# A new order of the pieces on all five engines, a rebuilt prologue, and products on a constant tile

**Profiler page.** The page is one execution under the profiler, slowest core; times in us unless marked ns, Lnnn a source line. Parts: engine busy times, 40 slices in busy tenths (PEclk is TensorE's granted clock), DMA queues, the critical chain, the costliest instruction groups (busy, mean ns, idle before and its releaser), DMA issues. The chain is left out here.

```text
span 1294.5 us, 20372 instructions
## 1 busy us (share of the span) xinstructions
PE 1195.2 (92%) x6790; PEld 738.0 (57%) x6790; DVE 968.8 (75%) x3018; ACT 701.0 (54%) x1412; POOL 284.7 (22%) x346
## 2 busy tenths in 40 slices
PE   3999999999999999999999999999999999999764
PEld 1445665656656565665656565565656656666542
DVE  3657496978879686887979788797868788795534
ACT  1245566483736647383754737375573837466422
POOL 3102130403131130313123021312303131222210
PEclk9999999999999999999999999999999999999887
DMA  8640513524251342525144252414325141400000
GB/s 203 146 67 25 99 50 50 107 34 86 58 87 50 58 99 34 98 49 84 50 62 95 34 114 41 76 50 66 90 38 119 34 74 42 82 2 1 9 9 9
DMA packets 42920, 83.38 MB, mean 64 GB/s; under 512 B 7104, under 2 KB 7744, under 8 KB 42688
## 3 DMA queue, kind: packets, MB, share of 16 engines
q1 hardware_dynamic: 38208, 65.31, 24.5%
q0 software_dynamic: 4608, 16.78, 7.7%
HBM read 77.60 MB, written 20.97 MB: 76 GB/s over the span
## 5 line engine op out<-in xcount | busy, mean ns | idle before, releaser
L1047 DVE CUSTOM_DVE_ANT_0 ring<-ring,barred 128x512 f32<-128x512 f32 x512 | 346.2, 705 | 69.2 <-PE ring L662 60.1
L889 ACT ACTIVATE probs<-ring 128x512 f32<-128x512 f32 x512 | 277.9, 597 | 134.1 <-PE ring L680 132.7
L662 PE MATMUL ring<-k_pack,q_pack 65*128 65x512 f32 x512 | 251.5, 540 | 44.1 <-DVE maxima L1047 35.3
L678 PE MATMUL ring<-q_pack,k_pack 66*128 66x512 f32 x512 | 245.1, 524 | 3.8 <-DMA q_pack<-shift 2.5
L680 PE MATMUL ring<-barred,ident 128*128 128x512 bf16 x512 | 204.4, 399 | 0.0
L1255 POOL TENSOR_TENSOR spread_mid<-moments_mid,eps_tile 128x4 f32<-128x4 f32 x64 | 13.5, 211 | 672.2 <-DVE moments_mid L1065 672.2
L662 PEld LDWEIGHTS ring<-k_pack,q_pack 65*128 65x128 f32 x512 | 99.9, 199 | 105.1 <-DVE maxima L1047 54.0
L960 ACT ACTIVATE agg_T<-B_bank 128x512 f32<-128x512 f32 x64 | 38.2, 596 | 192.7 <-PE B_bank L783 192.7
L695 PE MATMUL C_bank<-probs,values 128*32 128x512 f32 x1024 | 123.8, 602 | 0.0
L678 PEld LDWEIGHTS ring<-q_pack,k_pack 66*128 66x128 f32 x512 | 101.2, 198 | 34.2 <-ACT probs L889 13.6
L680 PEld LDWEIGHTS ring<-barred,ident 128*128 128x128 bf16 x512 | 50.5, 99 | 109.2 <-issue 95.2
(11 more groups left out here) (140 smaller groups left out, 2112.7 us busy)
## 6 DMA issues: line engine op xcount, KB each, us to landing
q_pack<-bounce SPq DMA_DIRECT2D x128, 128.0 KB, 3.9
k_pack<-bounce SPq DMA_DIRECT2D x128, 128.0 KB, 5.6
codes<-adj POOLq DMA_DIRECT2D x16, 512.0 KB, 5.3
codesT<-adjT POOLq DMA_DIRECT2D x16, 512.0 KB, 5.2
x_turned<-xT SPq DMA_DIRECT2D x16, 256.0 KB, 3.1
bounce<-q_hi SPq DMA_DIRECT2D x16, 256.0 KB, 3.1
bounce<-q_lo SPq DMA_DIRECT2D x16, 256.0 KB, 3.3
bounce<-k_hi SPq DMA_DIRECT2D x16, 256.0 KB, 3.5
```

Source lines behind the costliest of these rows:

```text
L662: nc.tensor.matmul(bank_of(g, "S", n)[:, :], q_pack[0:ONE_ROW + 1, h, t * P:(t + 1) * P], k_pack[0:ONE_ROW + 1, h, :], start=True, stop=Tr ...
L678: nc.tensor.matmul(bank_of(g, "T", n)[:, :], k_pack[:, h, kt * P:(kt + 1) * P], q_pack[:, h, :], start=True, stop=False)
L889: nc.scalar.activation(probs[slot % 4][:, j, :], bank_of(g, "T", n)[:, :], ACT.Exp, scale=SCALE).then_inc(exped, 1)
L1047: nc.vector.tensor_tensor_reduce(out=bank, in0=bank, in1=barred[p][:, n % TILES, :], scale=1.0, scalar=-3e38, op0=ALU.add, op1=ALU.max, ac ...
```

**Starting point.**

| | before |
|---|---|
| time, median of 3 runs | 1299.09 us (1297.57 to 1299.68) |
| profiled execution, its own time | 1296.46 us |
| span of its profile | 1294.5 us |
| TensorE matmul busy | 1195.2 us (92%) |
| VectorE, ScalarE, GpSimd busy | 968.8 (75%), 701.0 (54%), 284.7 us (22%) |
| mean granted TensorE clock | 0.97 |

**Reference program.**

```python
allowed = (adj > 0) | (swapaxes(adj, 1, 2) > 0) | eye
q, k, v = heads(split(x @ Wqkv.T + bqkv, 3))              # 8 heads of 16
attn = softmax(where(allowed, (q * scale) @ k.T, -inf))
y = layernorm(x + (attn @ v) @ Wo.T + bo) * g + b         # then relu(y @ W1.T) @ W2.T, residual, layernorm
x = layernorm(x + y)
e = leaky_relu(el[:, :, None] + er[:, None, :]); x = layernorm(x + softmax(where(adj > 0, e, NEG_BIG)) @ h)
x = layernorm(x + sum((adj == r) @ x @ weight[r] for r in 1..4) + bias)
conv(x) = x @ w_root + b + ((adj == 1).T @ x / deg) @ w_rel
x = layernorm(x + elu(conv2(elu(conv1(x)))))
```

**Change tried.** All tables (ramp, steady, drain) of all engines are written anew; below are the steady ones of VectorE and GpSimd. The steady tables hold the same pieces. In VectorE's, `late.apply.1` (four scalings of resid_late) stands before `late.rel_mask.2` and `.3` where it stood right behind `.3`; the boundary of the table is also shifted. The prologue loads the vectors and the first four weight blocks first and the rest later, projects the first graph's q, k and v into three banks, has ScalarE's first activation table loaded ahead, writes q and k (high and low parts) twice each to DRAM in the layout of the packs, so that a pack is one DMA of 64 partitions in place of four of 16 (for every graph), and folds weights and bias rows later, inside the first graph. `keep_busy` issues products of a constant tile, or of a mask tile, whose result nothing reads: 6, 14 and 10 in the prologue, and 12, 26, 18 and 10 at four places of the last two graphs.

```diff
+BUSY = {('late', 'turn_h1', 0, 14): 12, ('late', 'agg', 0, 15): 26, ('late', 'turn_y3', 0, 15): 18, ('late', 'turn_h1', 0, 15): 10}
+WARM_UP = (6, 14, 10)
+HI_PARTS, LO_PARTS = ((0, 1), (0, 2)), ((2, 3), (1, 3))
...
-for _n, _w in (("q", P), ("k", P), ("v", P), ("o", P), ("ff1", DFF), ("ff2", DFF), ("gat", P), ("gatT", P),
-               ("rel", RELS * P), ("root1", P), ("near1", P), ("root2", P), ("near2", P), ("ident", P)):
+for _n, _w in (("q", P), ("k", P), ("v", P), ("ident", P), ("o", P), ("ff1", DFF), ("ff2", DFF), ("gat", P), ("gatT", P),
+               ("rel", RELS * P), ("root1", P), ("near1", P), ("root2", P), ("near2", P)):
...
 DVE_ORDER = order("""
-    attn.S.11@1 late.resid.0@3 attn.S.12@1 attn.S.13@1 attn.S.14@1 attn.S.15@1 next.proj.1@0 late.stats.0@3
-    late.moments.0@3 attn.S.16@1 attn.S.17@1 late.apply.0@3 late.degree.0@3 late.low.0@3 mid.resid.1@2 mid.stats.1@2
-    mid.moments.1@2 attn.S.18@1 attn.S.19@1 mid.apply.1@2 attn.S.20@1 attn.S.21@1 late.root.0@3 late.pre.0@3
-    mid.stats.2@2 attn.S.22@1 late.elu.0@3 mid.moments.2@2 attn.S.23@1 attn.S.24@1 mid.apply.2@2 attn.S.25@1
-    late.part.0@3 attn.S.26@1 attn.S.27@1 late.part.1@3 mid.gat_max.0@2 mid.gat_max.1@2 attn.S.28@1 mid.gat_max.2@2
-    mid.gat_max.3@2 attn.S.29@1 mid.gat_top.0@2 attn.S.30@1 attn.S.31@1 next.barred.0@0 late.rel_mask.0 late.is_one.0
-    late.rel_mask.1 late.root.1@3 late.pre.1@3 late.elu.1@3 next.barred.1@0 late.resid.1@3 mid.gat_inv.0@2
-    attn.no_edge.0@1 late.stats.1@3 mid.resid.3@2 mid.stats.3@2 mid.moments.3@2 mid.apply.3@2 late.moments.1@3
-    mid.low.0@2 next.barred.2@0 attn.S.0 attn.S.1 mid.ctx.0 late.rel_mask.2 attn.S.2 attn.S.3 attn.S.4 late.rel_mask.3
-    late.apply.1@3 attn.S.5 mid.resid.0 mid.stats.0 mid.moments.0 attn.S.6 attn.S.7 mid.apply.0 attn.S.8 attn.S.9
-    next.proj.0 attn.S.10
+    mid.apply.0@2 next.proj.0@0 attn.S.10@1 attn.S.11@1 attn.S.12@1 late.resid.0@3 late.stats.0@3 attn.S.13@1
+    late.moments.0@3 attn.S.14@1 attn.S.15@1 next.proj.1@0 late.apply.0@3 attn.S.16@1 late.low.0@3 attn.S.17@1
+    mid.resid.1@2 mid.stats.1@2 mid.moments.1@2 attn.S.18@1 late.degree.0@3 attn.S.19@1 mid.apply.1@2 attn.S.20@1
+    attn.S.21@1 late.root.0@3 late.pre.0@3 mid.stats.2@2 attn.S.22@1 late.elu.0@3 mid.moments.2@2 attn.S.23@1
+    attn.S.24@1 mid.apply.2@2 attn.S.25@1 late.part.0@3 attn.S.26@1 attn.S.27@1 late.part.1@3 mid.gat_max.0@2
+    mid.gat_max.1@2 mid.gat_max.2@2 attn.S.28@1 mid.gat_max.3@2 attn.S.29@1 mid.gat_top.0@2 attn.S.30@1 late.root.1@3
+    attn.S.31@1 late.pre.1@3 next.barred.0@0 mid.gat_inv.0@2 next.barred.1@0 late.elu.1@3 late.rel_mask.0
+    late.rel_mask.1 late.resid.1@3 late.stats.1@3 late.is_one.0 mid.resid.3@2 mid.stats.3@2 mid.moments.3@2
+    next.barred.2@0 attn.no_edge.0@1 mid.apply.3@2 late.moments.1@3 mid.low.0@2 attn.S.0 attn.S.1 mid.ctx.0
+    late.apply.1@3 attn.S.2 late.rel_mask.2 late.rel_mask.3 attn.S.3 attn.S.4 attn.S.5 mid.resid.0 mid.stats.0
+    attn.S.6 mid.moments.0 attn.S.7 attn.S.8 attn.S.9
 """)
...
 POOL_ORDER = order("""
-    mid.y2.0@3 mid.rstd.0@2 mid.x1.0@2 late.rstd.0@3 mid.rstd.1@2 mid.y1.0@2 mid.rstd.2@2 mid.rstd.3@2 late.rstd.1@3
-    next.adj.0 next.adj.1 mid.x.0
+    next.adj.0 next.adj.1 mid.x.0 mid.y2.0@2 mid.rstd.0 mid.x1.0 late.rstd.0 mid.rstd.1 mid.y1.0 mid.rstd.2 mid.rstd.3
+    late.rstd.1
 """)
...
+        def proj_bank(g, n):
+
+            return (C_bank[:, :], B[0], B[1])[n] if first(g) else C_bank[:, :]
...
-            qkv = W_COLS["v"][1]
-            sp.dma_start(wts[:, 0:qkv], weights[:, 0:qkv]).then_inc(qkv_in, 16)
+            early = W_COLS["ident"][1]
+            sp.dma_start(cols[:, :], vec_cols).then_inc(qkv_in, 16)
+            sp.dma_start(wts[:, 0:early], weights[:, 0:early]).then_inc(qkv_in, 16)
             sp.dma_start(x_turned[:, :], xT[0]).then_inc(xT_loaded, 16)
-            sp.dma_start(cols[:, :], vec_cols).then_inc(qkv_in, 16)
-            sp.dma_start(rows[:, :, :].rearrange("p a b -> p (a b)"),
-                         vec_rows.partition_broadcast(P)).then_inc(rows_in, 16)
-            sp.dma_start(wts[:, qkv:], weights[:, qkv:]).then_inc(weights_in, 16)
...
-                    for s, src in ((qk_hi, (q_hi, k_hi)[n]), (qk_lo, (q_lo, k_lo)[n])):
-                        sp.wait_ge(s, g * 2 + (n + 1))
-                        sp.dma_start(bounce[p][2 * n + (s is qk_lo)], src[:, :].bitcast(F32)).then_inc(bounced, 16)
+                    sp.wait_ge(qk_hi, g * 2 + (n + 1))
+                    for part in HI_PARTS[n]:
+                        sp.dma_start(bounce[p][n, :, part], (q_hi, k_hi)[n][:, :].bitcast(F32)).then_inc(bounced, 16)
+                    sp.wait_ge(qk_lo, g * 2 + (n + 1))
+                    for part in LO_PARTS[n]:
+                        sp.dma_start(bounce[p][n, :, part], (q_lo, k_lo)[n][:, :].bitcast(F32)).then_inc(bounced, 16)
                 if what == "pack":
-                    alone(sp, bounced, g * 64 + 64)
+                    alone(sp, bounced, g * 128 + 128)
                     if not first(g):
                         sp.wait_ge(shifted, g * 32 + (16 * (n + 1) - 32))
-                    for dst, parts in ((q_pack, (0, 0, 1, 1)), (k_pack, (2, 3, 2, 3))):
-                        for b, part in enumerate(parts):
-                            src = bounce[p][part].rearrange("(h d) n -> d h n", h=HEADS)
-                            sp.dma_start(dst[b * HEAD:(b + 1) * HEAD, n * GROUP:(n + 1) * GROUP, :].bitcast(F32),
-                                         src[:, n * GROUP:(n + 1) * GROUP, :]).then_inc(packed[n], 16)
+                    for dst, src in ((q_pack, bounce[p][0]), (k_pack, bounce[p][1])):
+                        sp.dma_start(dst[0:PACK, n * GROUP:(n + 1) * GROUP, :].bitcast(F32),
+                                     src[n * GROUP:(n + 1) * GROUP].rearrange("h b d n -> (b d) h n")
+                                     ).then_inc(packed[n], 16)
...
+            sp.dma_start(wts[:, early:], weights[:, early:]).then_inc(weights_in, 16)
+            sp.dma_start(rows[:, :, :].rearrange("p a b -> p (a b)"),
+                         vec_rows.partition_broadcast(P)).then_inc(rows_in, 16)
...
+            def keep_busy(src, count):
+                for _ in range(count):
+                    nc.tensor.matmul(ring[0][:, :], src[:, 0:P], src[:, 0:NODES], start=True, stop=True)
...
+                if (role, what, n, g) in BUSY:
+                    keep_busy(barred[1][:, 0, :], BUSY[role, what, n, g])
...
+            pe.wait_ge(warm_in, 1)
+            keep_busy(probs[3][:, 0, :].bitcast(BF16), WARM_UP[0])
             pe.wait_ge(qkv_in, 32)
             for n in range(3):
                 project(0, n)
-
-            pe.wait_ge(weights_in, 16)
-            pe.wait_ge(gat_a_ready, 2)
-            nc.tensor.matmul(A[0][:, 0:P], bv_right, w("o"), start=True, stop=True)
-            nc.tensor.matmul(A[1][:, 0:P], w("gatT"), a_right, start=True, stop=True)
-            nc.tensor.matmul(A[1][:, P:P + 1], w("gatT"), col("a_l"), start=True, stop=True).then_inc(gat_w_psum, 1)
-            pe.wait_ge(dve_consts, 4)
-            pe.wait_ge(gat_w_ready, 1)
+            pe.wait_ge(dve_consts, 2)
+            keep_busy(probs[3][:, 0, :].bitcast(BF16), WARM_UP[1])
+            pe.wait_ge(bounced, 128)
+            keep_busy(probs[3][:, 0, :].bitcast(BF16), WARM_UP[2])
             steps(pe, PE_PROGRAM, piece)
...
+            act.wait_ge(pool_consts, 3)
+            nc.scalar.activation(act_first[:, :], minus_one[:, :], ACT.Exp)
```

More of the change, by code:

```diff
@@ L108 @@
[L108 to L112, removed]
@@ new lines @@
+    attn.T.9@14 mid.y1.0@13 late.part.1@12 attn.T.10@14 mid.h.0@13 mid.leaky.0@13 mid.leaky.1@13 mid.h.1@13
+    attn.T.11@14 mid.leaky.2@13 mid.leaky.3@13 late.near.1@12 mid.gat_top.0@13 attn.T.12@14 attn.T.13@14
+    mid.gat_exp.0@13 mid.gat_exp.1@13 mid.gat_exp.2@13 mid.gat_exp.3@13 attn.M.1@14 attn.T.14@14 attn.T.15@14
+    late.elu.1@12 mid.gat_turn.0@13 mid.gat_turn.1@13 mid.gat_turn.2@13 mid.gat_turn.3@13 attn.T.16@14 attn.T.17@14
+    attn.T.18@14 attn.T.19@14 attn.T.20@14 attn.T.21@14 attn.T.22@14 attn.T.23@14 attn.T.24@14 attn.C.0@14
@@ L235 @@
+    mid.gat_turn.3@15 mid.high.0@15 late.agg.0@15 late.agg.1@15 late.agg.2@15 late.agg.3@15 late.degree.0@15
+    late.high.0@15 late.y3.0@15 late.near.0@15 late.elu.0@15 late.part.0@15 late.part.1@15 late.h1.0@15 late.near.1@15
+    late.elu.1@15
 """)
@@ L260 @@
-    attn.S.22@1 attn.S.23@1 mid.stats.2@0 mid.moments.2@0 attn.S.24@1 attn.S.25@1 mid.apply.2@0 attn.S.26@1
-    attn.S.27@1 attn.S.28@1 mid.gat_max.0@0 mid.gat_max.1@0 mid.gat_max.2@0 mid.gat_max.3@0 mid.gat_top.0@0
-    attn.S.29@1 attn.S.30@1 attn.S.31@1 attn.no_edge.0@1 late.is_one.0@0 mid.gat_inv.0@0 mid.resid.3@0 mid.stats.3@0
-    mid.moments.3@0 mid.apply.3@0 mid.low.0@0 attn.S.0@2 attn.S.1@2 attn.S.2@2 mid.ctx.0@1 attn.S.3@2 attn.S.4@2
-    late.rel_mask.2@0 late.rel_mask.3@0 attn.S.5@2 attn.S.6@2 attn.S.7@2 mid.resid.0@1 mid.stats.0@1 next.proj.0@3
@@ L265 @@
```

(123 more changed lines are left out.)

323 lines of the change are left out of this document (154 added, 169 removed).

**Effect.** Run time went down by 3.0%.

The changed kernel takes 1258.16 us (median of 4 runs, 1257.87 to 1263.35) against 1299.38 before; the ratio is 0.9695, 95% interval 0.9668 to 0.9722.

The account below looks back on a forecast made before the run. TensorE was taken to set the pace in the steady part, stopping once per graph for VectorE's row maxima. Gains of 47 + 6 + 6 = 59 us were to bring 1299 to 1240 us, range 1224 to 1262.

Parts of the forecast that it names:

- steady part: Twelve steady periods: scalings ahead of rel_mask.2 and .3 avoid GpSimd's sums, removing up to 4.3 us each; 47 us counted.
- the start: Prologue: separate banks, early table load, small early weights and one large pack bring the first score forward by 6 us.
- the end: Last 96 us: constant products fill TensorE's idle time; up to 12 us lost to the clock, half counted, 6 us.
- The way to the other side: Twelve steady periods: a piece meets its producer late, one new 7 us stop each, making 1315 us; chance of slower 0.05.

**Why the prediction was right in its main term and wrong in another.**

The prediction said 1240 us (1224 to 1262) and the kernel took 1258.16, 41 us under the kernel before where 59 were forecast, 4 us inside the upper end of the range. The steady part held; the start went the other way.

**Right: the steady part, and its cause.** The forecast was that TensorE's one stop per graph (33.2 us in all) and the low clock behind it come from four scalings on VectorE that run beside three sums on GpSimd, and that the new order, which puts them earlier, frees about 47 us. The thirteen steady graphs take 917.4 us in place of 968.3, 50.9 less, and the granted clock of a steady period went from 0.98 to 1.00. This is the main cause of the measured outcome, and it is shown from both sides, on the kernel before (in the changed one the other moves were not undone singly). With these scalings alone moved, the kernel before fell from 1297.9 to 1251.1 us. With its order untouched and GpSimd made to wait until the scalings were done, it fell to 1241.5 us; the scalings went from 5.00 to 1.11 us both times. While they overlap, GpSimd's sums keep their 1.25 to 1.28 us each and VectorE bears it all: 5.00 is the 1.11 of the scalings and about the 3.8 of the three sums. One of the four scalings takes 4.22 us, about the three sums in a row, and the others about 0.34 (shortest, median and longest in ns; kernel before):

```profile
L1070 DVE TENSOR_SCALAR resid_late<-resid_late,moments_late,rstd_late x4: 335/337/4224, 449.7 to 454.4; 128x128 f32<-128x128 f32 x4
```

The Trainium skill (SBUF — State Buffer, section "SBUF: two separate sides") says that some VectorE instructions and GpSimd's share a port pair which one holds for the whole instruction while the other is fully blocked; the trace agrees, 5.00 us beside the sums and 1.11 without them.

**Right in sum: the end.** Half of the 12 us that TensorE lost there to the clock was counted, 6 us, for the products whose results nothing reads. The last part fell by 6.0 us, 107.1 to 101.1. That is a difference of two larger things: with the fillers taken out the changed kernel's last part is 111.2 us, so they are worth 10.1 us, and the new order without them is 4.1 us slower than the old. That half was the right share is therefore luck; that the products hold the clock up is shown (0.94 with them, 0.76 without).

**Wrong: the start, by 30 us in the profiles** (up to 8 less if the profiled executions' distance from their medians lies there). The step that failed reads that separate banks, the early table load, the small early weights and one large pack in place of four bring the first score forward by 6 us. It went from 29.08 to 40.74 us, and graph 2's attention ended 23.9 us later than before; that the ramp behind the first score could lose time too (12.2 us of the 23.9) was not considered. Most of the list was as good as forecast: with the old bounce put back and the code loads held until the first packs had landed, the first score starts at 24.07 us, graph 2's attention ends 6.2 us earlier than before, and the kernel takes 1234.7 us. Two things in the diff were not priced. The larger pack needs its sources in one layout, so q's and k's parts are written twice each, and these writes are slow: alone on the queues they move 179 GB/s at a mean engine share of 0.47. The Trainium skill (DMA: Bandwidth & Descriptors, section "Why a DMA increments its semaphore by 16 and not by 1") says that a DMA is spread over the largest number of engines, up to 16, that divides the outermost size on both sides; 128 partitions against the new layout's 8 heads would be 8 of 16, an estimate by that rule. The share of 0.47 agrees, and so does the old layout, with 128 on both sides: with the loads held its last writes, alone on the queues, ran at a share of 0.92 and 344 GB/s. The large pack itself gained about 2 us: from the end of the bounce to the first score it takes 7.3 us, four packs 9.6 with the same loads beside them. And GpSimd's ramp table now begins with four loads of 512 KB, issued at 10 to 12 us while the bounce runs; before, a piece that waits for x stood ahead of them and kept them back to 33 us. Holding the loads alone brings the first score to 32.49 us, the old bounce alone to 35.47, both to 24.07; the doubled bounce comes back as a wait of 5.4 us for the packs near 169 us, which was absent with the old bounce. The two gain 7.8 and 13.1 us singly and 30.0 together at graph 2. The surplus is not in TensorE's waits, which add, but in the pace of its products: up to the end of graph 2's attention its busy time on the same products falls by 4.5 and 3.2 us singly and by 17.2 together. With both, a product of the mask takes a mean of 391 or 392 ns from 60 us on; with the loads held alone its mean is still 542 ns between 100 and 130 us, with the old bounce alone 462. What lets the pace rise so much sooner was not separated, and the products on a constant tile in the prologue were not taken out singly.

**The way to the other side did not come.** A new stop of 7 us in every period was feared; from 250 to 1100 us TensorE's waits sum to under 3 us. (Its price was off too: twelve stops of 7 us on top of 1240 are 1324 us, not the 1315 forecast.)

**What to carry to other kernels.**

When an instruction's mean time is several times that of its twin in the same kernel, look at what the other engines do in just those microseconds; here one piece moved, or one wait added on the engine off the critical path, won 46.5 and 54.8 us in the steady part, where a rewrite of five tables won 50.9. In a prologue, list every transfer that is in flight while the critical one runs, and ask of each piece that is moved what it had been holding back. A DMA made larger is judged with the writes that its layout demands and by the share of the DMA engines while it runs.

**What the runs showed that was not expected.**

The clock column can be wrong in a trace's first part. From 50 to 70 us it says 1.00 before and 0.50 after; busy time by stretch, before and then after:

```profile
50.00:70.00 20.00, 20.00 (x49) 8.90 (x48) 10.71 (x27) 8.85 (x15) 0.00 (x0) 1.00 0.14 53
```

```profile
50.00:70.00 20.00, 19.14 (x48) 9.29 (x49) 13.26 (x35) 5.73 (x10) 0.00 (x0) 0.50 0.36 118
```

Yet the same product takes the same 650 ns in both (391 ns between 200 and 220 us before, where the steady part runs); groups of instructions in this stretch, busy and mean ns, before and then after:

```profile
L680 PE MATMUL ring<-barred,ident 128*128 128x512 bf16 x14 | 9.1, 650 | 0.0
```

```profile
L709 PE MATMUL ring<-barred,ident 128*128 128x512 bf16 x8 | 5.2, 650 | 0.0
```

The kernel before with only the scalings moved, whose start is the same, has the low clock in its column for the same stretch:

```profile
50.00:70.00 20.00, 20.00 (x58) 8.83 (x61) 11.63 (x32) 9.25 (x17) 0.00 (x0) 0.55 0.10 36
```

So it was most likely the lower level in both kernels there, and the low figures in the ramp after must not be read against the 1.00 before: the duration of one known product is the surer measure.
